# Final norm moved into the expert tiles' block, with PSUM banks and second slot buffer

**Profile.** One profiled execution on the slowest core, in us unless ns is written; L12 is line 12 of the kernel. 1 busy time (PEld: TensorE's weight loads), 2 busy tenths in 40 slices (PEclk: granted clock), 3 DMA queues, 4 the chain that ended last, 5 costly groups with the idle time before them and its releaser, 6 DMA issues. The chain is left out here.

```text
span 1066.2 us, 20269 instructions
## 1 busy us (share of the span) xinstructions
PE 926.3 (87%) x6154; PEld 665.3 (62%) x6154; DVE 845.8 (79%) x1731; ACT 729.9 (68%) x1927; POOL 558.1 (52%) x634
## 2 busy tenths in 40 slices
PE   3499999999999999999999999999995189999800
PEld 2266767766666677667666677676663167888600
DVE  4478888788878888898888888888875469888627
ACT  3187777878777887877788777777764256676504
POOL 1146446544765566466646656555663616766610
PEclk9789999999999999999999999999988589999955
DMA  7222222222223222222222222322232656666334
GB/s 227 58 62 52 56 70 51 50 67 68 50 65 78 66 56 67 65 67 67 69 51 75 73 61 53 82 73 50 58 110 75 216 214 238 241 234 239 120 110 127
DMA packets 67228, 104.27 MB, mean 98 GB/s; under 512 B 11116, under 2 KB 49913, under 8 KB 63537
## 3 DMA queue, kind: packets, MB, share of 16 engines
q1 hardware_dynamic: 59056, 90.53, 29.8%
q0 software_dynamic: 4992, 8.94, 2.8%
q10 hardware_dynamic: 3072, 3.51, 0.9%
HBM read 21.09 MB, written 15.50 MB: 34 GB/s over the span
## 5 line engine op out<-in xcount | busy, mean ns | idle before, releaser
L1187 POOL TENSOR_TENSOR four<-four 128x512 f32<-128x512 f32 x128 | 161.3, 1282 | 320.2 <-DVE ot L1133 169.9
L1008 ACT ACTIVATE prob<-ps,nmax 128x512 f32<-128x512 f32 (+3 forms) x512 | 264.5, 531 | 65.3 <-DVE nmax L1110 65.2
L1110 DVE TENSOR_REDUCE nmax<-ps 128x2 f32<-128x1024 f32 (+3 forms) x256 | 211.1, 824 | 8.8
L927 PE MATMUL ps<-ident,prob 128*128 128x128 f32 x1280 | 192.5, 281 | 10.9 <-ACT probt L1029 5.0
L927 PEld LDWEIGHTS ps<-ident,prob 128*128 128x128 f32 x1280 | 142.5, 141 | 62.3 <-ACT prob L1008 33.3
L1191 POOL TENSOR_TENSOR qk_lo<-four,qk_hi 128x512 fp32r<-128x512 f32 x128 | 162.3, 1292 | 0.6 <-ACT qk_hi L1036 0.5
L949 PE MATMUL ps<-probt,val 128*64 128x512 f32 (+3 forms) x1024 | 152.7, 440 | 0.2 <-ACT probt L1029 0.2
L1103 DVE TENSOR_TENSOR ps<-ps,tri 128x256 f32<-128x256 f32 x256 | 109.4, 427 | 52.9 <-PE ps L906 52.0
L1029 ACT COPY probt<-ps 128x512 f32<-128x512 f32 (+2 forms) x256 | 125.1, 523 | 23.5 <-PE ps L927 23.5
L1036 ACT CAST qk_hi<-four 128x512 fp32r<-128x512 f32 x128 | 79.4, 621 | 88.5 <-POOL four L1187 88.4
L1601 POOL DMA_INDIRECT results<-y,to_i x92 | 96.6, 1050 | 72.8 <-DVE y L1443 50.5
(11 more groups left out here) (222 smaller groups left out, 2133.8 us busy)
## 6 DMA issues: line engine op xcount, KB each, us to landing
four<-four SPq DMA_DIRECT2D x256, 128.0 KB
wt<-wall SPq DMA_DIRECT2D x23, 1024.0 KB, 4.8
xg<-slots SPq DMA_DIRECT2D x23, 288.0 KB, 3.8
hb<-h_hi SPq DMA_DIRECT2D x64, 64.0 KB, 2.0
hb<-h_lo SPq DMA_DIRECT2D x64, 64.0 KB, 1.9
y<-results SPq DMA_DIRECT2D x8, 512.0 KB, 7.4
x_all<-in_x SPq DMA_DIRECT2D x4, 512.0 KB, 10.1
h_hi<-rows SPq DMA_DIRECT2D x8, 256.0 KB, 2.7
```

The lines of the kernel that those rows point to most:

```text
L927: mm = e.transpose(ps[:, PT + at % 2, at_block * P:(at_block + 1) * P], prob[:, unit, kk * P:(kk + 1) * P], ident[:])
L1008: e.activation(prob[:, unit, 0:w], ps[:, bank_s(idx) + j, 0:w], ACT.Exp, bias=nmax[:, q.par, idx, j:j + 1], accum_out=den[:, q.par, 2 * i ...
L1110: e.tensor_reduce(nmax[:, q.par, idx, :], ps[:, bank:bank + 2, 0:w], AX.X, ALU.max, negate=True).then_inc(v_max, 1)
L1187: e.tensor_tensor(qk[:, cols], tt[:, cols], ur[:, cols], op=ALU.add).then_inc(g_qk, 1)
```

**Timings so far.**

| what | us |
|---|---|
| median of 3 runs | 1068.29 |
| lowest and highest run | 1065.59, 1068.37 |
| the profiled execution, its own time | 1068.13 |
| span of the profiled execution | 1066.2 |

**Computes.**

```python
mod = (_silu(L0_c) @ L0_wmod).reshape(8, 6, 1, -1)
sa, ca, ga, sb, cb, gb = ...          # ga, gb kept away from 0
h = _layernorm(x) * (1 + ca) + sa
x = x + ga * attention(h, W_qkv, W_out)       # rotary, causal, 16 heads
h = _layernorm(x) * (1 + cb) + sb
x = x + gb * ffn(h, ...)

def ffn(x, gate_w, expert_bias, w_up, w_down):
    weights = softmax(x @ gate_w.T + expert_bias)
    top_w, top_i = top_k(weights, 2)
    top_w = top_w / (sum(top_w) + 1e-6)
    out = sum over e of sparse_w[..., e] * (gelu(x @ w_up[e].T) @ w_down[e].T)
    mu, var = mean(out), mean((out - mu) ** 2)
    return (out - mu) * rsqrt(var + 1e-5) + x
```

**Patch.** The final norm no longer has a block of its own: SyncE waits for the scatters of results itself and loads them into the space of the expert weights, ScalarE writes the normed rows to the eight PSUM banks, and VectorE multiplies them from there. In the first half the addition to `x_all` goes to GpSimd, and the second half's factors are computed after one multiplication, not after four multiplications and additions. The slot numbers get two buffers. At the start of the experts' block all four pieces of the raw weights have buffers of their own (the later two in the space of `hf`, `yt` and `y4`, so that TensorE waits for all low parts before the first tile), `gb` is copied earlier, `low` of the first two waits until GpSimd has the last sequence's factors, and the raw weights of the last two are copied to PSUM banks by ScalarE, from where VectorE subtracts. The copy of the experts' ends stands ahead of the third low part, the tile table between the third and the fourth.

```diff
--- before.py
+++ after.py
@@ -212,7 +212,7 @@
         at = share
         at2 = sb(rt, "at2", [P, 2, TB, NX])
         at3 = sb(rt, "at3", [P, 2, TB])
-        slots = sb(rt, "slot_of", [P, TB, 2], I32)
+        slots = [sb(rt, f"slot_of{p}", [P, TB, 2], I32) for p in range(2)]
         r1 = sb(rt, "r1", [P, 4, TB])
         best, place, total, under = (r1[:, i, :] for i in range(4))
         base = sb(rt, "base", [P, NX])
@@ -448,9 +448,9 @@
             e.wait_ge(done, tick.after(1))
             e.tensor_reduce(at3[:], at2[:], AX.X, ALU.add).then_inc(done, 1)
             e.wait_ge(done, tick.after(1))
-            if due(b):
-                e.wait_ge(d_xs, 16 * 2 * TB * b)
-            e.tensor_copy(slots[:].rearrange("p t k -> p k t"), at3[:]).then_inc(r_slot, 1)
+            if due(b - 1):
+                e.wait_ge(d_xs, 16 * 2 * TB * (b - 1))
+            e.tensor_copy(slots[b % 2][:].rearrange("p t k -> p k t"), at3[:]).then_inc(r_slot, 1)
 
         def r_scatter(e, b, first_, last):
             if first_ == 0:
@@ -458,7 +458,7 @@
                 e.wait_ge(r_row, b + 1)
                 e.wait_ge(r_tail, b + 1)
             for k in range(first_, last):
-                e.indirect_dma_start(xs, bass.IndirectOffsetOnAxis(slots[:, k // 2, k % 2:k % 2 + 1], 0),
+                e.indirect_dma_start(xs, bass.IndirectOffsetOnAxis(slots[b % 2][:, k // 2, k % 2:k % 2 + 1], 0),
                                      rows[b % 2][:, k // 2, :], None).then_inc(d_xs, 16)
 
         def spare_read(e, i, c):
@@ -620,7 +620,7 @@
         raw = [four[:, 2 * p:2 * p + 2, :].rearrange("p a t -> p (a t)") for p in range(2)]
 
         def sp_raw(e, q):
-            e.dma_start(raw[q % 2], (w_up, w_down)[q // 2][:, q % 2 * WH:(q % 2 + 1) * WH]).then_inc(d_e[q], 16)
+            e.dma_start(raw[q], (w_up, w_down)[q // 2][:, q % 2 * WH:(q % 2 + 1) * WH]).then_inc(d_e[q], 16)
 
         att = ctx.enter_context(ExitStack())
         h_lo = sb(att, "h_lo", [P, NT * P], F32R)
@@ -1278,13 +1278,95 @@
             cross = sb(ph, "cross", [P, NX, NX])
             begun = sb(ph, "begun", [P, 2, NTL, NX])
             tiles = sb(ph, "tiles", [P, 4, NTL])
-            s_gb, s_gbc, s_whi, s_wlo, v_ended, v_table, r_t = (
-                sem("c_" + n) for n in ("gb", "gbc", "whi", "wlo", "ended", "table", "rt"))
+
+            plain = wall[:].rearrange("p x k i -> p (x k i)").bitcast(F32)
+            y2 = plain[:, 0:NT * 2 * E].rearrange("p (n k f) -> p n k f", k=2, f=E)
+            z = plain[:, NT * 2 * E:NT * 2 * E + B * S].rearrange("p (a t f) -> p a t f", a=B, f=E)
+            minus = sb(ph, "minus", [P, NT])
+            HALVES = 2
+            NH2 = NT // HALVES
+            PER = B // HALVES
+            d_y2 = [sem(f"e_y2{b}") for b in range(B)]
+            v_sum, v_st, v_dve, v_var, a_root, v_fac, a_z, v_z, v_out0, v_out1, d_out = (
+                sem("e_" + n) for n in ("sum", "st", "dve", "var", "root", "fac", "z", "vz", "out0", "out1", "dout"))
+            v_out = (v_out0, v_out1)
+
+            def norm_of(b):
+
+                return ps[:, (b + 4) % B, :].rearrange("p (t f) -> p t f", f=E)
+
+            def half_rows(g):
+                return slice(g * NH2, (g + 1) * NH2)
+
+            def load_results(e):
+                for p in range(3):
+                    e.wait_ge(d_wt[p], 16 * ((NTL + 2 - p) // 3))
+                for p in range(4):
+                    e.wait_ge(d_ys[p], 16 * TB * ((NTL + 3 - p) // 4))
+                yv = ys.rearrange("(n p k) f -> p n (k f)", p=P, k=2)
+                for b in range(B):
+                    n = slice(b * TB, (b + 1) * TB)
+                    e.dma_start(y2[:, n].rearrange("p n k f -> p n (k f)"), yv[:, n, :]).then_inc(d_y2[b], 16)
+
+            def end_sums(e, b):
+                m = slice(b * TB, (b + 1) * TB)
+                e.wait_ge(d_y2[b], 16)
+                e.tensor_tensor(y2[:, m, 0, :], y2[:, m, 0, :], y2[:, m, 1, :], op=ALU.add).then_inc(v_sum, 1)
+                e.wait_ge(v_sum, b + 1)
+                for t in range(TB):
+                    e.bn_stats(stats[:, b * TB + t, :], y2[:, b * TB + t, 0, :]).then_inc(v_st, 1)
+
+            def end_begin(e, tick, g):
+                n = half_rows(g)
+                e.wait_ge(v_st, NH2 * (g + 1))
+                factors_begin(v_dve, tick, e, lambda k: stats[:, n, k], mean[:, n],
+                              [tmp[:, i, n] for i in range(3)]).then_inc(v_var, 1)
+
+            def end_factors(e, tick, g):
+                n = half_rows(g)
+                e.wait_ge(a_root, g + 1)
+                factors_end(v_dve, tick, e, rstd[:, n], tmp[:, 3, n], [tmp[:, i, n] for i in range(3)]).then_inc(v_dve, 1)
+                e.wait_ge(v_dve, tick.after(1))
+                e.scalar_tensor_tensor(out=minus[:, n], in0=mean[:, n], scalar=-1.0, in1=rstd[:, n],
+                                       op0=ALU.mult, op1=ALU.mult).then_inc(v_fac, 1)
+
+            def end_norm(e, g):
+                n = half_rows(g)
+                e.wait_ge(v_var, g + 1)
+                e.activation(tmp[:, 3, n], tmp[:, 1, n], ACT.Sqrt).then_inc(a_root, 1)
+                for b in range(g * PER, (g + 1) * PER):
+                    e.wait_ge(v_fac, g + 1)
+                    e.wait_ge(v_y, NTL)
+                    for t in range(TB):
+                        m = b * TB + t
+                        ins = e.activation(norm_of(b)[:, t, :], y2[:, m, 0, :], ACT.Identity,
+                                           bias=minus[:, m:m + 1], scale=rstd[:, m:m + 1])
+                    ins.then_inc(a_z, 1)
+
+            def end_gate(e, b):
+                e.wait_ge(a_z, b + 1)
+                e.tensor_tensor(z[:, b], norm_of(b), over(b), op=ALU.mult).then_inc(v_z, 1)
+
+            def end_result(e, b):
+                m = slice(b * TB, (b + 1) * TB)
+                e.wait_ge(v_z, b + 1)
+                e.wait_ge(v_g, 2 * B)
+                e.tensor_tensor(x_all[:, m, :], x_all[:, m, :], z[:, b], op=ALU.add).then_inc(v_out[b // PER], 1)
+
+            s_gb, s_gbc, s_whi, s_wlo, s_bank, v_ended, v_table, r_t = (
+                sem("c_" + n) for n in ("gb", "gbc", "whi", "wlo", "bank", "ended", "table", "rt"))
+
+
+            hf = sb(ph, "hf", [P, 4, S])
+            yy = sb(ph, "yy", [P, 4, S])
+            yt, y4 = yy[:, 0:2, :], yy[:, 2:4, :].rearrange("p j (t f) -> p j t f", t=TB)
+            raw.append(hf[:].rearrange("p a t -> p (a t)"))
+            raw.append(yy[:].rearrange("p a t -> p (a t)"))
 
             def weight(q):
 
                 half = slice(NX // 2 * (q % 2), NX // 2 * (q % 2 + 1))
-                return (raw[q % 2].rearrange("p (x i) -> p x i", i=I), wall[:, half, 2 * (q // 2), :],
+                return (raw[q].rearrange("p (x i) -> p x i", i=I), wall[:, half, 2 * (q // 2), :],
                         wall[:, half, 2 * (q // 2) + 1, :])
 
             def high(e, q):
@@ -1297,6 +1379,20 @@
                 e.wait_ge(s_whi, q + 1)
                 e.tensor_tensor(lo, raw_, hi, op=ALU.subtract).then_inc(s_wlo, 1)
 
+            def bank(e, q):
+
+                e.wait_ge(d_e[q], 16)
+                if q == 3:
+
+                    e.wait_ge(r_base, B + 1)
+                e.copy(ps[:, 4 * q - 8:4 * q - 4, :], raw[q].rearrange("p (a t) -> p a t", t=S)).then_inc(s_bank, 1)
+
+            def low_of_bank(e, q):
+                raw_, hi, lo = weight(q)
+                e.wait_ge(s_whi, q + 1)
+                e.wait_ge(s_bank, q - 1)
+                e.tensor_tensor(lo, ps[:, 4 * q - 8:4 * q - 4, :], hi, op=ALU.subtract).then_inc(s_wlo, 1)
+
             def tile_table(e):
                 done, tick = r_t, Count()
                 full, heads, ends = (many[:, i, :] for i in range(3))
@@ -1308,7 +1404,6 @@
                 def by_expert(a):
                     return a.unsqueeze(2).to_broadcast([P, NTL, NX])
                 e.wait_ge(r_base, B + 1)
-                e.tensor_copy(ended[:], base[:]).then_inc(v_ended, 1)
                 e.tensor_tensor(full, base[:], base0, op=ALU.subtract).then_inc(done, 1)
                 e.wait_ge(done, tick.after(1))
                 e.tensor_tensor(cross[:], full.unsqueeze(2).to_broadcast([P, NX, NX]),
@@ -1348,11 +1443,8 @@
             xg = sb(ph, "xg", [P, 3, TB, ROW])
             xt_hi = sb(ph, "xt_hi", [P, 2, S], F32R)
             xt_lo = sb(ph, "xt_lo", [P, 2, S], F32R)
-            hf = sb(ph, "hf", [P, 4, S])
             hh = sb(ph, "hh", [P, 4, S], F32R)
             hl = sb(ph, "hl", [P, 4, S], F32R)
-            yt = sb(ph, "yt", [P, 2, S])
-            y4 = sb(ph, "y4", [P, 2, TB, E])
             mine = sb(ph, "mine", [P, TB, 2, NX])
             to = sb(ph, "to", [P, 4, TB, 2])
             to_i = sb(ph, "to_i", [P, 4, TB], I32)
@@ -1471,9 +1563,8 @@
             with nc.Block() as block:
                 @block.sync
                 def _(e):
-                    for q in range(2, 4):
-                        e.wait_ge(s_wlo, q - 1)
```

(126 more changed lines are left out.)

**Estimate beforehand.** The prediction took the chains at two places where TensorE stands still, the experts' start and the end, to bound the gain: 8.5 + 4.6 - 1.0 + 4.5 = 16.6 us, so 1051.7 us, within 1046.5 and 1057.0.

**Effect.** Run time went down by 1.6%.

| what | before | after |
|---|---|---|
| median of the runs, us | 1066.94 (4 runs, 1063.42 to 1068.37) | 1048.35 (4 runs, 1047.62 to 1050.91) |
| the profiled execution, its own time | 1068.13 | 1050.91 |
| its span | 1066.2 | 1049.0 |

The time after is 0.9835 of the time before, with a 95% interval of 0.9803 to 0.9867: 17.6 us less, between 14.2 and 21.0. The forecast was 1051.7 us.

A forecast was written before the change was run, and what follows sets the result against it.

The forecast's parts named there:

- Results read as soon as they have landed, 8.5 us: At the border of the two blocks: SyncE waits for the scatters itself, giving back 8.5 of 8.7 us.
- The second half's factors ahead of three multiplications and four additions, 4.6 us at the end: Final norm: with one multiplication left ahead of the factors, ScalarE's last sixteen activations and the end come 4.6 us earlier.
- GpSimd's leaving of the block may show at the end, 1 us off: Program's end: GpSimd's four additions should not set the end, but its leaving may show; 1.0 us taken off the gain.
- the border's 8.7 us is GpSimd's own leaving and comes again at the program's end: Counter-case, full return at the end plus PSUM-copy delay: about 1068 to 1070 us; chances 0.02 no change, 0.02 slower.
- Factors 4.0 us earlier at the start of the experts, 4.5 us at the first tile: Experts' start: holding back the subtraction brings factors 4.0 us earlier; 4.5 us counted, at least 3, at most 6.
- GpSimd's sixteen scatters set the load: Experts' start: these scatters set the first tile's row load; some still run beside subtractions, so 4.5 us is counted.
- the copies to PSUM would delay the fills by 8 us: Experts' start, part of the counter-case: extra PSUM copies delay ScalarE's routing and the fills by another 8 us.
- The tiles' loop keeps its pace: Between the two changed places: the tiles' loop keeps its work and pace, with no term in the sum.

**Why the time came near the forecast though two steps of it failed.**

The main cause of the gain is the removed border of two blocks: 9.6 us of the 13.1 that the parts touched by the change gave in the traces. With the border alone put back, the wait from the start of the last scatter of results to the first read of results went from 2.25 to 12.09 us and the median from 1048.35 to 1056.13 us. Of the 9.6 us some came back at the program's end: with the border put back, the stretch from the first read of results to the end took 33.73 us instead of 36.54, so the border alone was worth 7.0 us and the new order of the norm 2.9 (36.64 to 33.73).

- *Results read as soon as they have landed, 8.5 us.* Right, and 1.1 us too small. The forecast counted the 2.1 us of landing from the end of the last scatter's issue (1018.7 us), but they run from its start (1017.69). In the kernel before GpSimd left the block by a DRAIN of 8.88 us, which began when the scatters had landed, and every engine waited for it at the border. Now SyncE waits for the landing alone.
- *The second half's factors ahead of three multiplications and four additions, 4.6 us at the end.* Right for the factors: they start 20.3 us behind the first read of results instead of 24.9. Of this 1.0 us is lost at once, since one of their products took 1.18 us beside an addition of GpSimd instead of 0.17, and VectorE's last addition ended 3.3 us earlier, not 4.6 (30.62 instead of 33.95 us behind the read).
- *GpSimd's leaving of the block may show at the end, 1 us off.* This is the first step that failed, a term of the sum that was too small. It took 3.2 us, and with the loss above the whole new order of the norm gave 0.1 us (36.64 and 36.54 us from the first read to the end). The forecast named the case that the border's 8.7 us is GpSimd's own leaving and comes again at the program's end, but gave it 1 us in the sum and did not lay it on one line with GpSimd's four additions: the last of these ended 27.4 us behind the read, 9.1 us more is 36.5, and without it the end could have come at about 33.3 us, an estimate from VectorE's last addition at 30.6 and the 2.7 us by which the end followed it before. The leaving did come again in full, but all except 3.2 us of it lay beside other work. Three runs show it. With 0.10 us of useless work put on GpSimd behind VectorE's last addition, the last stretch grew by 3.3 us to 39.86. With the four additions on VectorE it fell by 2.0 us to 34.52, although VectorE had more to do. With the border back, and GpSimd's additions in a block without scatters, it was 33.73.
- *Factors 4.0 us earlier at the start of the experts, 4.5 us at the first tile.* The size was nearly right: the factors came 4.0 us earlier and the first tile's rows were loaded 4.0 us earlier. Without VectorE's wait for the factors, and with everything else of the change, 3.7 of these were gone. With the wait alone and nothing else, only 1.5 us were there (37.47 to 35.99).

  The second step that failed is the reason that the forecast gave, that GpSimd's sixteen scatters set the load. GpSimd's last scatter of rows ended 5.4 us earlier (34.1 to 28.7 us behind the first cast of raw weights, which opens the experts' block), but landed 4.8 us behind, not 3.4, so 1.4 us of that were lost. In all eight traces the load followed the start of the transfers of fill rows by 14.2 to 14.6 us, while it followed the end of the last scatter's issue by anything from 3.3 to 5.2 us. In these 14 us the fills, the first tile's weights and the last scatters moved 4 MB at 281 GB/s, with the DMA queues 90% busy in the first 12 us, in the kernel before and in the kernel after.

  So the gain most likely came by the start of the fills (no run moved them alone), 23.18 us behind the first cast before and 19.03 after. The fills wait for a copy that stands behind the last slot numbers in VectorE's order: with the wait for the factors alone, these waited 2.77 us for the landing of earlier scatters in the single buffer, and the fills came 2.6 us later than after. The wait makes the time, and the second slot buffer lets it through; without the wait the rest of this stage's change is worth 0.25 us. The subtractions from PSUM kept two late scatters at 0.96 us instead of 1.9, but no run shows a gain from that: the load followed the fills by 14.3 and 14.4 us where they were lengthened. The forecast's fear that the copies to PSUM would delay the fills by 8 us did not come true.
- *The tiles' loop keeps its pace.* Nearly: 0.6 us slower (165.05 to 165.61 us), in all five traces with this order of the experts' start (165.59 to 165.64); with the wait for the factors alone it was 165.42. The granted clock was 0.50 of full speed, that is 1.2 GHz, while TensorE stood still; in the 3 us that begin 8.4 us behind the load of the first tile's rows it was 0.94 before and still 0.50 after, and 0.98 in the 3 us that follow. What held it back was not tried.

The forecast's sum was 16.6 us; its parts measured 9.6 + 0.1 + 4.0 - 0.6 = 13.1. The end, which was to give 4.6 - 1.0 = 3.6 us and gave 0.1, makes the difference. The time came to 1048.35 us all the same, 18.6 below the median before. That it came so near the forecast is in part luck, since what made up for the missing 3.5 us lies outside the parts that the forecast counted. Part of the rest is no effect of the change: VectorE's first statistics began at 10.1 us in one trace of the kernel before, at 6.0 in another of the same kernel, and at 6.1 in that of the kernel after, and the first cast of the experts' block lay anywhere from 806.7 to 815.2 us in eight traces, 7.5 us apart in the two of the kernel before. From the first statistics to the first cast it took 801.7 to 805.1 us in three traces without the second slot buffer and 800.6 to 805.0 us in five with it. Sixteen further runs of the kernel before had a median of 1065.49 us and lay between 1059.67 and 1068.87. The interval of the ratio, 14.2 to 21.0 us, just leaves 13.1 out, so a small effect in front of the touched parts is neither shown nor excluded, and the cause of the remaining microseconds stays open.

The page "SBUF — State Buffer" of the Trainium skill, section "🔬 SBUF: two separate sides", says that VectorE and GpSimd share a pair of ports that is locked for a whole instruction, by a VectorE operation with two inputs in SBUF among others, the latter only against a GpSimd operation that reads SBUF. The traces agree, in both directions: 2.31 and 2.12 us for GpSimd's small products beside subtractions of 2.2 us each, and 1.18 us for VectorE's small product beside GpSimd's addition of 1.26. They also agree in what leaves GpSimd free: scatters of 0.96 us beside a subtraction that reads PSUM, 1.77 to 2.73 beside one with both inputs in SBUF.

**What to carry to other kernels.**

Ahead of a border between blocks, look at what GpSimd did in the block. After 108 scatters GpSimd's DRAIN ended 8.9 us behind its last work, after 48 scatters 4.0 us behind it, and a wait for the landing alone inside one block cost 2. When such a border is removed the same time must be counted again from GpSimd's last work to the program's end, so its last work should be early: moving four additions back to the busier VectorE made the last stretch of this kernel 2.0 us shorter. Where a load waits for several kinds of transfers and the DMA queues are full, look for the one whose start it follows at a constant distance; here it was the fills and not the scatters, although the scatters landed last. And a long subtraction on VectorE with both inputs in SBUF should start only when GpSimd's short chain beside it is through.

**What the runs showed that was not expected.**

- GpSimd's leaving shows in the trace as an instruction of its own, a DRAIN that ended 8.9 us behind its last work in the block with 108 scatters, 4.0 us in the block with 48 and 0.1 us in a block with none.
- GpSimd's 9.1 us at the program's end belong to the block in which it issued indirect transfers. With a border behind the scatters, four additions of GpSimd in the next block let that block end 3.2 us behind VectorE's last addition, and SyncE waited 0.2 us for another engine there; in one block with the scatters it waited 2.9 us for the same additions.
- Two traces of one unchanged kernel differed by 7.4 us in their spans (1066.2 and 1058.8), 4.1 us of it before the first statistics, while the three parts at its end that the change touches agreed within 0.1 us each. Stretches between the same instructions told effects of half a microsecond apart where medians could not.
